# Delta rule and mixture of experts: when the slots of a token group are found

**Trace summary.** How to read it: one execution, slowest core, us unless ns; L and a number is a source line. 1 busy time by engine, 2 the same in 40 slices (tenths; PEclk the granted TensorE clock), 3 DMA queues, 4 the chain that set the end, 5 groups by cost and what they waited for, 6 DMA issues and landing times. The chain is left out here.

```text
span 4267.6 us, 70521 instructions
## 1 busy us (share of the span) xinstructions
PE 3202.6 (75%) x23804; PEld 2545.3 (60%) x23804; DVE 2624.5 (61%) x7588; ACT 1592.7 (37%) x3152; POOL 2138.0 (50%) x2266
## 2 busy tenths in 40 slices
PE   5399999999969999999531467357777775999960
PEld 5277777777736666666421345256666664988850
DVE  5566767767647777777457941256677775355542
ACT  3144444444426666666210222122222221544430
POOL 0356665666444444444210047412576667676666
PEclk6599999999979999999655567679888886999985
DMA  5100000100054000000040034500011014766662
GB/s 159 35 20 18 18 23 18 23 18 18 10 220 187 1 1 1 1 1 1 18 111 0 0 65 92 112 17 1 22 35 34 30 33 131 222 212 204 202 185 58
DMA packets 230375, 273.12 MB, mean 64 GB/s; under 512 B 44138, under 2 KB 155626, under 8 KB 229994
## 3 DMA queue, kind: packets, MB, share of 16 engines
q1 hardware_dynamic: 184618, 206.62, 15.2%
q0 software_dynamic: 45440, 62.34, 6.6%
HBM read 129.17 MB, written 139.49 MB: 63 GB/s over the span
## 5 line engine op out<-in xcount | busy, mean ns | idle before, releaser
L2723 POOL DMA_INDIRECT pair_rows<-f_n,f_slots x384 | 379.7, 989 | 160.2 <-issue 108.8
L2735 POOL DMA_INDIRECT f_gath<-done_rows,f_slots x384 | 362.4, 944 | 173.0 <-issue 115.8
L418 POOL DMA_INDIRECT t_q_top<-q_rows,t_top_col x256 | 290.0, 1133 | 98.0 <-issue 68.3
L1174 POOL TENSOR_TENSOR w_qk<-w_t 128x512 f32<-128x512 f32 x128 | 162.7, 1271 | 310.4 <-DVE w_t L1511 310.4
L1406 ACT ACTIVATE w_probs<-w_masked,w_bias,w_root 128x128 f32<-128x128 f32 (+1 forms) x512 | 252.6, 543 | 73.7 <-DVE w_bias L1537 73.7
L1289 PEld LDWEIGHTS w_bank<-w_v,w_probsT 128*128 128x128 f32 x1536 | 197.6, 193 | 100.3 <-ACT w_probsT L1415 85.5
L572 PEld LDWEIGHTS t_sums<-t_v,t_probsT 128*102 128x102 f32 x2048 | 220.2, 177 | 42.6 <-issue 36.1
L733 ACT COPY t_probsT<-t_turned 128x408 f32<-128x408 f32 x256 | 126.9, 496 | 308.8 <-PE t_turned L559 308.8
L2813 PE MATMUL f_bank<-d_mid,d_inv 128*128 128x128 f32 x768 | 179.2, 332 | 70.0 <-ACT d_mid L3052 70.0
L1533 DVE CUSTOM_DVE_ANT_0 w_masked<-w_bank,w_win_mask 128x128 f32<-128x128 f32 (+1 forms) x512 | 162.3, 354 | 111.0 <-PE w_bank L1270 107.1
L572 PE MATMUL t_sums<-t_v,t_probsT 128*102 128x17 f32 x2048 | 220.9, 241 | 4.6 <-ACT t_probsT L733 4.0
(11 more groups left out here) (437 smaller groups left out, 9038.0 us busy)
## 6 DMA issues: line engine op xcount, KB each, us to landing
pair_rows<-w_zeros SPq DMA_DIRECT2D x80, 512.0 KB, 6.6
f_xg<-pair_rows SPq DMA_DIRECT2D x160, 256.0 KB
done_rows<-f_yg SPq DMA_DIRECT2D x160, 256.0 KB
q_xT<-in_xT SPq DMA_DIRECT2D x32, 256.0 KB, 2.8
q_rows<-q_q SPq DMA_DIRECT2D x32, 256.0 KB, 2.7
t_xT<-in_xT SPq DMA_DIRECT2D x32, 256.0 KB, 2.7
t_x<-in_x SPq DMA_DIRECT2D x32, 256.0 KB, 2.8
sum<-r_zeros SPq DMA_DIRECT2D x16, 512.0 KB, 5.9
```

The costliest lines, as they stand in the source:

```text
L418: pool.indirect_dma_start(out=q_top[u][0:TOP, h * HD0:(h + 1) * HD0], out_offset=None, in_=dram["q_rows"], in_offset=bass.IndirectOffsetOn ...
L1174: nc.gpsimd.tensor_tensor(qk[u][:, t, w, :], t1[u][:, r % 2, :, :].rearrange("p h c -> p (h c)"), t2[u][:, r % 2, :, :].rearrange("p h c - ...
L2723: pool.indirect_dma_start(out=keep.pair_rows[c], out_offset=bass.IndirectOffsetOnAxis(ap=slots[:, t * TOP_K + k:t * TOP_K + k + 1], axis=0 ...
L2735: pool.indirect_dma_start(out=gath[t % GATHERED][:, k, :], out_offset=None, in_=keep.done_rows[c], in_offset=bass.IndirectOffsetOnAxis(ap= ...
```

**Timings so far.**

| what | us |
|---|---|
| median of 3 runs (lowest to highest) | 4283.13 (4281.62 to 4301.12) |
| the profiled execution, its own time | 4269.29 |
| its span | 4267.6 |
| TensorE busy (75%), granted clock 0.845 | 3202.6 |
| VectorE busy (61%) | 2624.5 |
| GpSimd busy (50%) | 2138.0 |
| 384 sends (L2723), mean 0.989 each | 379.7 |
| find: own-expert mask (L3388), median of 16 | 1.751 |
| find: mask times place (L3394), median of 16 | 1.759 |
| find: sum over experts (L3398), median of 16 | 1.753 |
| first and last own-expert mask, at | 3024.4 and 3612.8 |

**Reference program.**

```python
h = h + _L1_attn_ref(_layernorm(h), ...)     # S = lam*S; S += k (x) eta*(v - S^T k); o = S^T q; layer norm
h = h + _L1_ffn_ref(_layernorm(h), ...)
...
scores = xf @ w_gate.T
top_vals, top_idx = jax.lax.top_k(scores, TOP_K)
expert_weights = jax.nn.softmax(top_vals, axis=-1)
...
routed = jnp.einsum('ted,te->td', y, comb)
return routed + shared
```

**Change tried.** A group that isn't the first of its chunk has its slots found one turn earlier than before: `mark_experts` (the place of each expert and the own-expert mask) after the subtraction of level 2, the rest after that of level 3. The first group of a chunk is still found after level 1 of the turn in which it is sent, as its table is made at the end of the turn before. Group 13 is found in the last turn, so two groups instead of three are found between lots. The turns in which groups are sent don't change.

```diff
+def found_ahead(n):
+    following = SLOT_TURNS[n + 1] if n < TURNS1 else LATE_SLOTS[:1]
+    return [g for g in following if g not in FIRST_GROUP]
+
+FOUND_LATE = [g for g in LATE_SLOTS if g not in found_ahead(TURNS1)]
...
-        SLOTS = 1
+        SLOTS, MARK_AHEAD, FIND_AHEAD = 1, 2, 3
...
-                def find_slots(g):
-                    def done(n):
-                        dve.wait_ge(slot_step, SLOT * g + n)
+                def mark_experts(g):
                     i, c = in_chunk(g), CHUNK_OF[g]
                     of_group = found_f[:, GT * i:GT * (i + 1), :]
...
                         ALU.is_equal).then_inc(slot_step, 1)
+
+                def find_slots(g):
+                    def done(n):
+                        dve.wait_ge(slot_step, SLOT * g + n)
                     done(2)
...
-                        if l == SLOTS:
-                            for of in SLOT_TURNS[n]:
+                        for of in SLOT_TURNS[n]:
+                            if l == SLOTS and of in FIRST_GROUP:
+                                mark_experts(of)
+                                find_slots(of)
+                        for of in found_ahead(n):
+                            if l == MARK_AHEAD:
+                                mark_experts(of)
+                            if l == FIND_AHEAD:
                                 find_slots(of)
...
-                    if n < len(LATE_SLOTS):
-                        find_slots(LATE_SLOTS[n])
+                    if n < len(FOUND_LATE):
+                        mark_experts(FOUND_LATE[n])
+                        find_slots(FOUND_LATE[n])
```

**Forecast.** GpSimd's sends were taken to nearly bound the turn. Turns were to gain 12 + 11 - 4, near 19 us, fewer finds between lots about 6 us, the clock perhaps a few: 4256 us, range 4238 to 4273.

**Effect.** New time over old: 0.9899, so faster.

The changed kernel takes 4243.52 us (median of 4 runs, 4242.75 to 4252.54), the kernel before 4286.23 us beside it; the ratio is 0.9899, 95% interval 0.9871 to 0.9928. The profiled executions have spans of 4267.6 us before and 4241.6 us after. The trace of after comes to turn 6 at 3034.2 us, that of before at 3023.0 us: 11.1 us of difference ahead of everything that was changed.

The account below looks back on a forecast made before the run.

Parts of the forecast that it names:

- The wait of TensorE for VectorE and that of GpSimd for the slots both go: In a sending turn, TensorE's 3.66 us idle before the second subtraction and GpSimd's 4.03 us wait for slots both disappear.
- The two pieces of the find fit into gaps of VectorE: On VectorE, about 2.1 us of marking fits a 4.32 us gap, the remaining 4.5 us or so one of 4.68 us.
- GpSimd sets the limit afterwards, and a find beside sends costs it 2.4 us: In sending turns, GpSimd's sends nearly bound the turn, with 0.84 us of end wait; each find beside them costs 2.4 us.
- Six turns gain about 2 us each, 12 in all: Six sending turns with a moved find gain 4.0 - 2.4 plus 0.5 of slack, about 2 us each.
- Three turns without a find gain 3.6 us each: Three sending turns left without a find gain about 3.6 us each, counted as 11 us.
- Three turns with a second find lose 1.5 us each: Three turns finding a chunk's first group get a second find beside the sends, about 1.5 us longer each.
- Two finds between lots, not three, save 6 us: After the turns, only two finds instead of three lie between lots, saving about 6 us more.
- A higher clock may add a few us: A higher TensorE clock, from fewer pauses, may add a few us of gain.
- A find beside sends could cost GpSimd 6 us, and the kernel end at 4294 us: Strongest way to slower: three first turns lose about 5.5 us, six others 2 us each; slower was given 0.05.

**Why the prediction was right, and which term was too small.**

The kernel went from 4286.2 to 4243.5 us. The main cause: in the turns that send tokens, two paths of almost equal length run side by side to the same end, the inverse on TensorE, ScalarE and VectorE, and GpSimd's list of 24 sends. The 6.6 us find stood ahead of both; found a turn earlier it stands ahead of neither. Nine turns with a find moved away or gone gave 34.2 us in eight of them (24.4 in turns 7, 8, 11, 12, 15 and 16, whose find was moved to another place in the turn; 9.8 in turns 9 and 13, which hold no find any more) and 0.3 in the ninth, turn 17. With the find put back ahead of the inverse in those six turns, the sends still free of it, they went back to 47.7 us on average (before 47.2, after 43.1) and the kernel to 4267.8 us; with the inverse left free and the sends of the eight turns held back to about where they started before, the six took 46.6 us and the kernel 4273.0 us. So neither path alone carries the gain of these turns. The traces show 36.5 us of gain up to the fifth lot, the medians 42.7 us, with an interval of 31 to 55 us.

- *The wait of TensorE for VectorE and that of GpSimd for the slots both go.* Right. TensorE's pause of 3.66 us before the second subtraction's result is gone, and GpSimd's wait of 4.03 us for the slots is 0.18 us.
- *The two pieces of the find fit into gaps of VectorE.* Right: in turn 7 the marking left 1.91 us of its gap, the rest filled its own to the end. That the find is divided was hardly needed: with it in one piece after level 3, turns 6 to 16 took 500.7 us, not 498.1.
- *GpSimd sets the limit afterwards, and a find beside sends costs it 2.4 us.* Right. The 24 sends take 33.5 to 34.2 us from first to last in the six turns with a moved find beside them and 31.4 to 31.7 us without one (2.3 us of difference on average), and in those six GpSimd goes from the last send to the norm of h without a wait.
- *Six turns gain about 2 us each, 12 in all.* This is the step that was mis-sized: they gained 4.1 us each, 24.4 in all. The turns together gave 31.2 us where 19 was forecast, and this term makes nearly all of the difference. The prediction let the sends start 4.0 us earlier, by the wait that it saw. They start 5.3 us earlier (2.70 us into the turn, not 8.02), because the inverse square root of the norm, which GpSimd computes ahead of them (the root), also fell, from 2.40 to 1.01 us: it had run beside the find's mask. And GpSimd's wait at the end of the turn, 0.84 to 1.18 us in five of the six, was counted as 0.5. Added up, 5.3 - 2.3 + about 1 gives 4.0. Where the find was put back beside the root, the root took 2.40 us again.
- *Three turns without a find gain 3.6 us each.* Two gained 4.9 us each, the third 0.3: there no inverse runs any more, and the first lot waited 40 us from the start of the turn with either kernel. Before, the chain of waits runs there through the loads of the weights and of the first rows, which end 35.2 us into the turn; after, the find that moved there ends right at the gate, at 40.3 us. Whether the loads would hold the lot without that find was not tried. The sum missed little, -10.1 and not -11, but by luck: the first two gained more than was forecast and the third almost nothing.
- *Three turns with a second find lose 1.5 us each.* They lost 1.1 us on average: their sends took 2.4 to 3.4 us longer, and GpSimd had waited 1.5 to 1.9 us at their end before.
- *Two finds between lots, not three, save 6 us.* They saved 5.3 us: 8.8 us for a lot with a find, 3.7 without.
- *A higher clock may add a few us.* The granted clock over turns 6 to 16 is 0.86 before and 0.89 after, and the level behind the removed pause had eight matmuls in 1.55 us, not 2.08, as the clock granted over them was 0.66, not 0.50. With the find put back ahead of the inverse, a pause of 4.19 us and the 2.08 us at 0.50 were back. It helps the inverse, which in turn 8 has its outputs 4.9 us earlier for a pause of 3.7 us removed. But in the turns with a find GpSimd sets the end, so little of it reaches the time there; in the two turns without one GpSimd waits for VectorE, and it can.
- *A find beside sends could cost GpSimd 6 us, and the kernel end at 4294 us.* It cost 1.9 to 3.4 us in the nine turns that have one there.

The row of the root shows how the mask made it longer: in the turn at 3121 us of the kernel before, the root started 0.22 us after the mask, took 2.40 us and ended 0.87 us after the mask did; in every turn without the mask there it takes 1.01 to 1.02 us. The Trainium skill, SBUF — State Buffer, "Who interferes with whom", says that a VectorE instruction with two SBUF inputs contends with a GpSimd instruction that reads SBUF, and that the order of issue decides which of the two is blocked. The root agrees: the mask has two inputs in SBUF, the root reads SBUF, and it came second.

**What to carry to other kernels.**

When one piece of work stands ahead of two parallel paths of a loop, the gain of moving it is what the slower path gets, so both have to be added up to their common end; taking it off one of them alone bought little here (0.6 us a turn off the inverse alone, nothing off the sends alone, 4.1 us off both). Look at the idle time at that meeting point: 0.84 us on GpSimd said that the two paths were within a microsecond of each other. And an instruction that ran beside the moved work may get faster by itself: compare its length in turns with and without that work (1.01 and 2.40 us stood in the trace of before already).

**What the runs showed of the hardware that was not expected.**

All sixteen inverse square roots of the norm that GpSimd computes in each kernel, by source line: least, median and largest duration in ns. The kernel before and then the changed one.

```profile
L2715 POOL TENSOR_TENSOR f_rstd<-f_rstd,f_half_neg x16: 1006/2397/2407, 2855.6 to 3553.6; 128x4 f32<-128x4 f32 x16
```

```profile
L2724 POOL TENSOR_TENSOR f_rstd<-f_rstd,f_half_neg x16: 1006/1008/2396, 2865.0 to 3533.7; 128x4 f32<-128x4 f32 x16
```

Operands of the same 128 x 4 took either 1.01 to 1.02 or 2.39 to 2.41 us, with nothing between: 2.40 in the twelve turns of before (three of after) whose find starts just ahead of it, 1.01 in all others. The sends show it too: those that start during the mask or the product take 1.4 to 2.6 us in turns 6 to 16 of the changed kernel, but those that start during the sum over experts 0.96 us (the send at 3096.84 us in the turn shown), though that runs as long. For a send the order of the starts is not the whole of it: two that started 0.38 us ahead of the mask took 0.95 us (at 3314.66 us) and 2.96 us (at 3583.50 us, between lots) in the changed kernel; why is not shown. How much a find costs GpSimd depends on where the sends happen to stand: with the find in one piece after level 3, the sends of turn 7 took 0.9 us longer than before, those of turn 8 2.1 us.
